# Halves of rows in the first four groups of a two-layer graph network, and layer 0 of groups 5 to 7 moved in the order

### What does this kernel compute?

```python
# x (4096, 256) f32, adj (4096, 4096) int32 of 0 and 1
s = adj @ x[:, 0];  s = where(sum(adj, 1) > 0, s, 0)
x = layernorm(x + relu(x @ w_self.T + s[:, None] * sum(w_neigh, 1)))          # layer 0
mask = adj > 0;  deg = max(sum(mask, 1), 1)
nb = (mask @ x / deg) @ W_nb + b_nb
x = layernorm(x + relu(concat(x @ W_self + b_self, nb) @ W_comb + b_comb))    # layer 1
```

### Which lines change?

The chunks of groups 0 to 3 are cut otherwise: four tiles of columns for half of the rows, eight chunks for rows 0 to 255 of the group and then eight for the rest, each brought by two DMAs. Neighbour sums, their transposes and VectorE's chain run once for each half (two tiles), the sums as 64 matmuls of 256 columns a group. Layer-0 products 10 to 15 (groups 5 to 7) stand earlier in TensorE's list, in other banks, and ScalarE copies them out. Two buffers of x1 change places, and the list of TensorE is rewritten for halves; groups 4 to 7 keep whole chunks.

```diff
-        L0_BANK = {g: work if g == 6 else [L4, L5] for g in range(GROUPS)}
+        L0_BANK = {g: work if g == 5 else acc0 if g == 6 else [L4, L5] for g in range(GROUPS)}
...
-AHEAD = {1: 6, 2: 6, 3: 6}
-SPLIT_BEHIND = {0: (9, 12, 14), 1: (10, 13, 15), 2: (11, 14, 15), 3: (12, 15, 15), 4: (13, 15, 15), 5: (15, 15, 15),
-                6: (15, 15, 15)}
+HALVED = 4
+HI = IW // 2
+HC = CHUNKS // 2
+SPLIT_BEHIND = {0: ((1, 0), (1, 7), (1, 6), (1, 9)), 1: ((1, 14), (2, 3), (2, 5), (2, 9)),
+                2: ((2, 14), (3, 3), (3, 6), (3, 10)), 3: ((3, 15), (4, 3), (4, 9), (4, 12)),
+                4: ((5, 13), (5, 15), (5, 13), (5, 15)), 5: ((6, 15),) * 4, 6: ((7, 15),) * 4}
+TAKE_BEHIND = {(0, 14): 10, (0, 15): 11, (1, 0): 12, (1, 1): 13, (1, 2): 14, (1, 3): 15}
...
+                g, c = chunk // CHUNKS, chunk % CHUNKS
+                if g >= HALVED:
+                    sp.dma_start(stage[slot], adjT[chunk]).then_inc(adj_in[slot], 16)
+                    return
+                for e in range(2):
+                    src = adjT[g * CHUNKS + 2 * (c % HC) + e].rearrange("p (t i) -> p t i", t=CT)
+                    dst = stage[slot][:, e * IW:(e + 1) * IW].rearrange("p (t i) -> p t i", t=CT)
+                    sp.dma_start(dst, src[:, :, c // HC * HI:(c // HC + 1) * HI]).then_inc(adj_in[slot], 16)
...
             def convert(g, c):
                 n = g * CHUNKS + c
-                act.wait_ge(adj_in[slot_of(n)], 16 * len(uses(n)))
-                o = (g * JT + c * CT) * IW
-                nc.scalar.activation(mask8[:, o:o + CT * IW], stage[slot_of(n)], ACT.Sign, saturate=False
-                                     ).then_inc(S["mask_ready"], 1)
+                act.wait_ge(adj_in[slot_of(n)], arrived(n))
+                if g >= HALVED:
+                    o = (g * JT + c * CT) * IW
+                    dst, src = mask8[:, o:o + CT * IW], stage[slot_of(n)]
+                else:
+                    o = (g * JT + c % HC * 2 * CT) * IW
+                    dst = mask8[:, o:o + 2 * CT * IW].rearrange("p (j i) -> p j i", j=2 * CT
+                                                                )[:, :, c // HC * HI:(c // HC + 1) * HI]
+                    src = stage[slot_of(n)].rearrange("p (j i) -> p j i", j=2 * CT)
+                nc.scalar.activation(dst, src, ACT.Sign, saturate=False).then_inc(S["mask_ready"], 1)
...
+            def take_l0(n):
+                g, half = n // 2, n % 2
+                act.wait_ge(S["l0_ready"], n + 1)
+                nc.scalar.copy(l0_32[:, g * GD + half * 2 * D:g * GD + (half + 1) * 2 * D], L0_BANK[g][half][:, :]
+                               ).then_inc(S["l0_late"], 1)
...
+                    if (g, c) in TAKE_BEHIND:
+                        take_l0(TAKE_BEHIND[g, c])
...
             def layer0_products(n):
...
-                if g == 6:
+                if g == 5:
                     pe.wait_ge(S["xT_taken"], 2 * TURNED)
+                elif g == 6:
+                    pe.wait_ge(*((S["wscale_steps"], 1), (S["bias_steps"], 1))[half])
                 elif g == 7:
-                    pe.wait_ge(S["l1_taken"], TPG)
+                    pe.wait_ge(S["l0_taken"], 9 + half)
...
+            copy_sums(0, 0)
+            degrees(0, 0)
...
             for g in range(GROUPS):
-                chain(g)
-                if g == 0:
-                    take_l0(5, 0)
-                    take_l0(5, 1)
-                elif g == 1:
-                    take_l0(7, 0)
-                    take_l0(7, 1)
+                if g >= HALVED:
+                    copy_sums(g)
+                    degrees(g)
+                    chain(g)
+                    neighbour_scale(g)
+                    split_x1(g, 0)
+                    split_x1(g, 1)
+                    take_l1(g, range(TPG))
+                    if g < GROUPS - 1:
+                        close_row(g)
+                    continue
+                if g >= 1:
+                    copy_sums(g, 0)
+                    degrees(g, 0)
+                    take_l1(g - 1, (2, 3))
+                chain(g, 0)
+                if g >= 2:
+                    close_row(g - 1)
+                copy_sums(g, 1)
+                split_x1(g, 0)
+                degrees(g, 1)
+                chain(g, 1)
                 neighbour_scale(g)
-                if g == 0:
-                    take_l0(6, 0)
-                split_x1(g)
-                if g == 0:
-                    take_l0(6, 1)
-                take_l1(g)
-                if 1 <= g < GROUPS - 1:
+                take_l1(g, (0, 1))
+                split_x1(g, 1)
+                if g == HALVED - 1:
+                    take_l1(g, (2, 3))
                     close_row(g)
...
+            def neighbour_sums(g, first, end, h=0):
+                per = 2 * CT if g < HALVED else CT
+                cols = slice(h * HI, (h + 1) * HI) if g < HALVED else slice(0, IW)
+                if g == 0 and h == 0 and first == 0:
                     pe.wait_ge(S["xs_ready"], 2)
                 elif first == 0:
-                    pe.wait_ge(S["comb_taken"], g)
-                for j in range(first, end):
-                    if j % CT == 0:
-                        pe.wait_ge(S["mask_ready"], g * CHUNKS + j // CT + 1)
-                    q = j % 4 * SREP
-                    last = mm(Sb[q:q + SREP, :], xs[:, j * SREP:(j + 1) * SREP],
-                              mask8[:, (g * JT + j) * IW:(g * JT + j + 1) * IW],
+                    pe.wait_ge(S["comb_taken"], part(g, h))
+                for j in range(first * per, end * per):
+                    if j % per == 0:
+                        pe.wait_ge(S["mask_ready"], g * CHUNKS + h * HC + j // per + 1)
+                    q, o = j % 4 * SREP, (g * JT + j) * IW
+                    last = mm(Sb[q:q + SREP, cols], xs[:, j * SREP:(j + 1) * SREP],
+                              mask8[:, o + cols.start:o + cols.stop],
                               start=(j < 4), stop=(j >= JT - 4), tile_position=(0, q))
...
+            def turn_x1(g, p):
+                pe.wait_ge(S["x1_ready"], g * TPG + 2 * p + 2)
+                if p == 0 and g >= 1:
+                    pe.wait_ge(S["l1_taken"], TPG * g)
+                if p == 1 and g == 0:
+                    pe.wait_ge(S["l0_late"], 6)
...
-            neighbour_sums(0, 10, 16)
+            neighbour_sums(0, 5, HC)
             fold_weights()
-            neighbour_sums(0, 16, 20)
+            columns(0, 0)
+            neighbour_sums(0, 0, 2, 1)
             sum_maxima()
             layer0_products(8)
             layer0_products(9)
-            neighbour_sums(0, 20, 26)
+            neighbour_sums(0, 2, 5, 1)
             fold_bias()
-            neighbour_sums(0, 26, JT)
-            for g in range(GROUPS):
-                if g >= 1:
-                    neighbour_sums(g, AHEAD.get(g, 0) * CT, JT)
+            layer0_products(10)
+            layer0_products(11)
+            neighbour_sums(0, 5, HC, 1)
+            def row_until(g, j0, j1):
+                for j in range(j0, j1):
+                    aggregate_row(work, g, j, j == 0, False)
+            def diagonal(g):
+                for k in range(TPG):
+                    y_of(g * TPG + k)
+                    last = aggregate_row(work, g, g * TPG + k, False, k == TPG - 1)
+                last.then_inc(S["row_ready"], 1)
+            layer0_products(12)
+            columns(0, 1)
+            turn_x1(0, 0)
+            for n in range(13, 16):
+                layer0_products(n)
+            layer1_products(0, 0)
+            layer1_products(0, 1)
+            neighbour_sums(1, 0, 4)
+            turn_x1(0, 1)
+            neighbour_sums(1, 4, 6)
+            layer1_products(0, 2)
+            layer1_products(0, 3)
+            neighbour_sums(1, 6, HC)
+            columns(1, 0)
+            pe.wait_ge(S["l0_late"], 4)
+            row_0(0, range(TPG))
+            for g in range(1, HALVED):
+                lower = TPG * g
+                if g >= 2:
+                    row_0(g - 1, (0, 1))
+                    diagonal(g - 1)
+                    row_0(g - 1, (2, 3))
+                neighbour_sums(g, 0, 6, 1)
+                turn_x1(g, 0)
+                begun = 0
+                if g >= 2:
+                    pe.wait_ge(S["own_ready"], TPG * (g - 2) + TPG)
+                    begun = 2
+                    row_until(g, 0, begun)
+                neighbour_sums(g, 6, HC, 1)
+                columns(g, 1)
+                layer1_products(g, 0)
+                layer1_products(g, 1)
                 if g == 1:
-                    layer0_products(14)
-                elif g >= 2:
-                    row_0(g - 1, (0,))
+                    pe.wait_ge(S["l0_late"], 2)
+                row_until(g, begun, lower - 2)
+                turn_x1(g, 1)
+                row_until(g, lower - 2, lower)
+                layer1_products(g, 2)
+                if g + 1 < HALVED:
+                    neighbour_sums(g + 1, 0, HC)
```

(192 more changed lines are left out.)

### Where does the old version spend its time?

How to read it: one execution, slowest core, us unless ns; L and a number is a source line. 1 busy time by engine, 2 the same in 40 slices (tenths; PEclk the granted TensorE clock), 3 DMA queues, 4 the chain that set the end, 5 groups by cost and what they waited for, 6 DMA issues and landing times.

```text
span 359.2 us, 6862 instructions
## 1 busy us (share of the span) xinstructions
PE 340.4 (95%) x2775; PEld 268.6 (75%) x2775; DVE 202.6 (56%) x759; ACT 166.3 (46%) x205; POOL 13.8 (4%) x26
## 2 busy tenths in 40 slices
PE   7988969989999999999999999999999999999992
PEld 4765645756857867876896788678877888888882
DVE  3435694775946746625905650466015999461965
ACT  1435878979697766575673663200011224220200
POOL 8000000000000000000000210000000000000000
PEclk9999998999999999999999999999999999999999
DMA  7999999999999959996994893000000112200110
GB/s 274 410 387 410 410 407 410 404 408 411 407 409 384 388 177 330 343 322 229 328 347 162 292 348 125 1 2 2 0 2 2 59 60 88 89 32 29 47 44 29
DMA packets 23855, 80.88 MB, mean 225 GB/s; under 512 B 2720, under 2 KB 3376, under 8 KB 23824
## 3 DMA queue, kind: packets, MB, share of 16 engines
q1 hardware_dynamic: 21456, 72.16, 52.9%
q0 software_dynamic: 2368, 8.28, 6.1%
HBM read 76.24 MB, written 4.19 MB: 224 GB/s over the span
## 4 chain that ended last, share of the span: by engine, by line
PE 72%; DMA 19%; DVE 4%; ACT 3%; issue 0%; SPq 0%; DVEq 0%
PE work L685 36%; DMA arena<-adjT_dram 19%; PE acc L685 10%; PE L L733 8%; PE L L685 6%; PE T L733 3%; PE S L669 2%; PE T L685 2%; PE S L685 2%; ACT mask L232 2%; PE T L678 1%; PE work L623 1%; PE L L718 1%; PE T L718 1%; DVE yhl L379 0%
## 5 line engine op out<-in xcount | busy, mean ns | idle before, releaser
L685 PE MATMUL work<-yhl,mask 128*128 128x256 f16 x1312 | 147.0, 273 | 0.0
L685 PEld LDWEIGHTS work<-yhl,mask 128*128 128x128 fp8e4 x1312 | 128.4, 98 | 16.4
L232 ACT ACTIVATE mask<-arena 128x1024 fp8e4<-128x1024 int32 x95 | 98.7, 1055 | 47.3 <-DMA arena<-adjT_dram 47.1
L685 PE MATMUL acc<-yhl,mask 128*128 128x256 f16 x384 | 44.4, 273 | 0.0
L685 PEld LDWEIGHTS acc<-yhl,mask 128*128 128x128 fp8e4 x384 | 37.1, 98 | 6.6 <-issue 2.5
L232 ACT ACTIVATE mask<-mask 128x1024 fp8e4<-128x1024 int32 x33 | 34.2, 1055 | 11.1 <-DMA mask<-adjT_dram 11.1
L413 DVE TENSOR_TENSOR x1T_lo<-T,x1T_hi 128x512 f16<-128x512 f32 x8 | 5.5, 692 | 56.3 <-ACT x1T_hi L238 56.3
L278 ACT ACTIVATE mask<-mask,shift,rstd 128x256 f32<-128x256 f32 x20 | 10.4, 589 | 38.8 <-DVE shift L573 38.8
L420 DVE SCALAR_TENSOR_TENSOR yhl<-L,yhl 128x256 f16<-128x256 f32 x24 | 10.2, 424 | 23.8 <-ACT yhl L244 23.7
L669 PE MATMUL S<-mask,xs 128*32 128x512 fp8e4 x256 | 19.2, 382 | 4.4 <-ACT mask L232 4.4
L238 ACT CAST x1T_hi<-T 128x512 f16<-128x512 f32 x8 | 4.6, 577 | 39.4 <-PE T L718 39.4
(11 more groups left out here) (138 smaller groups left out, 353.6 us busy)
## 6 DMA issues: line engine op xcount, KB each, us to landing
arena<-adjT_dram SPq DMA_DIRECT2D x95, 512.0 KB, 7.1
mask<-adjT_dram SPq DMA_DIRECT2D x33, 512.0 KB, 8.2
mask<-xtile_dram POOLq DMA_DIRECT2D x7, 512.0 KB, 7.1
mask<-xT_dram POOLq DMA_DIRECT2D x6, 512.0 KB, 19.2
out_dram<-mask SPq DMA_DIRECT2D x10, 256.0 KB, 2.1
mask<-xtile_dram SPq DMA_DIRECT2D x1, 512.0 KB, 4.0
mask<-wc_dram POOLq DMA_DIRECT2D x1, 512.0 KB, 14.5
out_dram<-spare SPq DMA_DIRECT2D x2, 256.0 KB, 2.4
```

The source lines that it names most:

```text
L232: nc.scalar.activation(mask8[:, o:o + CT * IW], stage[slot_of(n)], ACT.Sign, saturate=False).then_inc(S["mask_ready"], 1)
L685: last = mm(dst, mask8[:, o:o + P], yhl[:, (2 * j + part) * D:(2 * j + part + 1) * D], start=(clear and part == 0), stop=(stop and part == ...
```

### What were the times without the change?

| what | value |
|---|---|
| median of 3 runs (lowest to highest) | 360.93 us (360.05 to 363.81) |
| the profiled execution, own time | 360.97 us |
| its span in the profile | 359.2 us |
| TensorE busy | 340.4 us (95%) |
| VectorE busy | 202.6 us (56%) |
| ScalarE busy | 166.3 us (46%) |
| DMA on the chain that ended last | 19% of the span |

### What happened to the run time?

The edit cost 8.1% of the run time.

Slower: 391.48 us median against 361.38 us, ratio 1.0813 (95% interval 1.0741 to 1.0885). 361.38 us is the median of the kernel before with a fourth run added; each further experiment was measured beside fresh runs of it (medians 360.94 to 361.88 us), and its ratio is against those. The profiled execution took 391.95 us with a span of 390.2 us (before 359.2 us), mean granted clock 0.947 (before 0.994). TensorE is busy 349.6 us and idle 40.6 us; before it was 340.4 and 18.8 us.

The account below looks back on a forecast made before the run. TensorE was taken to bound the kernel; 1.70 + 1.28 + 1.28 + 1.28 + 1.5 = 7.0 us at stake, less 1 to 2 us for narrower matmuls, net about 5.5 us, gave 355.5 us, range 350.5 to 362.

Parts of the forecast that it names:

- its way to the slower side: Groups 0 to 3: 1 KB pieces move slower; at 15%, chunks 12 us late, near 365 us; slower by over 1%: 0.14.
- the sum of the forecast: TensorE's early waits and clock loss, 1.70 + 1.28 + 1.28 + 1.28 + 1.5 = 7.0 us at stake, less 1 to 2 us.
- relief of VectorE: Groups 0 and 1: ScalarE's copies of layer 0 replace VectorE's and take away two TensorE waits of 1.28 us each.
- The central step: Groups 0 to 3: tiles 0 and 1 reach x1 during half 1's arrival; group 0's transpose waits were 1.70 and 1.28 us.
- VectorE has room: A second reciprocal-root chain per group lengthens VectorE's work, but that engine has room; no size given.
- a gain of 1.5 us: Layer 0 after group 0's transpose waits: eight products at lowered clock take 3.28 us, sixteen at full clock 3.63; 1.5 us lost.
- TensorE hardly waits after 105 us: TensorE bounds the kernel and hardly waits outside the first 105 us, so only early idle and clock time can be won.
- The two 1.28 us waits for copies: Second transposes of groups 0 and 1 wait for VectorE's layer-0 copies, 1.28 us each; ScalarE's copies remove both.
- 7.0 us of idle and clock: Early TensorE waits of 1.70, 1.28, 1.28 and 1.28 us plus 1.5 us of clock loss, all at stake.
- The narrower sums: Neighbour sums: 128 more, narrower matmuls cost 1 to 2 us extra, bound 9.6 us; today's 256 take 19.2 us.

### Why was the prediction wrong?

The kernel was forecast at 355.5 us, 1.5% faster; it took 391.48 us where 361.38 was measured before, 8% slower. The main cause is the coming in by halves: 9.6 us are the small pieces that it makes of each transfer, 8.8 us ScalarE standing still between its mask conversions, and 12 us are left for the work done half by half. The three were taken off one after the other, so the sizes hold in this order, and each is good to 2 or 3 us (each run's interval is 0.6%, or 2 us, to either side).

1. **The pieces of 1 KB, 9.6 us of the 30.** With each half-chunk laid together in DRAM (pieces of 4 KB, one DMA a chunk in place of two), the lists of TensorE, VectorE and ScalarE unchanged, the kernel took 381.87 us; with only group 0 so, 382.89 us (one run). So nearly all of it comes with group 0's chunks, and by the traces mostly in the first 25 us: from 5 to 25 us a second queue brings weights and x, and the adjacency's part fell from 3.99 to 2.25 MB. The second chunk reached ScalarE at 21.25 us in place of 11.83, TensorE stood 6.53 us on a neighbour sum in front of products that needed no adjacency, and its granted clock averaged 0.57 from 15 to 30 us. In the kernel before, the same pieces, put in alone, cost 15 us (376.41 us). The prediction named this as its way to the slower side, but as a rate (15% slower, 12 us late, about 365 us). The rate came out (1.50 us a chunk in place of 1.28, 17%), but mending groups 1 to 3, where only the rate acts, gave only 1.0 us more. The step that failed is the place of the cost: the loss of share beside the other queue was not thought of, and the sum of the forecast had no term for the pieces.
2. **ScalarE standing at its new places, 8.8 us.** Its copies and casts stand between mask conversions. Where the work that one needs is not done, no chunk is converted, no buffer comes free and the stream stops: 10.15 us at the first layer-0 copy (ScalarE worked 3.67 of the 15 us from 45 on, the DMA moved 192 GB/s). With these jobs placed later, on top of the 4 KB layout, the kernel went from 381.87 to 373.10 us. A wait far behind goes with it: 5.77 us in group 4, 6.13 us with the 4 KB layout. Moving only group 4's jobs earlier gave 2.0 us, not clear of noise, as the wait went on to group 5; with the earlier groups' jobs mended it shrank to 1.97 us. The prediction counted ScalarE's copies only as relief of VectorE. This step failed: it never asked what stands behind them on the engine that feeds the stream.
3. **The work by halves, the 12 us left at 373.10 us.** The earlier layer-0 products, alone in the kernel before and with ScalarE's copies at late places, change nothing (361.67 us). So far as the two parts of the change add up, what is left belongs to the halves; this is by exclusion, as no run took it away. The central step, that tiles 0 and 1 reach x1 while half 1 is still arriving, failed. In the changed kernel the transposes of half 0's x1 start at 59.70 us, when seven of half 1's eight chunks had long been converted (by 44.7 us), and later than those of the whole group before (51.59 us). In the kernel before, VectorE's list has the weights' and the bias's preparation until 42.0 us, and group 0's sums are done then too. With the 4 KB layout alone half 0's sums were ready at 38.3 us, but its chain stands in the list behind that preparation, which ended at 48.0 us, and the chains ran one behind the other from there:
```profile
38.13 0.16 DVE L375 SCALAR_TENSOR_TENSOR scol<-sparts,ssum 128x2 f32<-128x2 f32 x1
...
47.22 0.42 DVE L546 TENSOR_TENSOR biasb<-acc,biasb 128x256 f32<-128x256 f32 x1 [1.67 <-PE acc L721]
...
48.01 0.88 DVE L428 SCALAR_TENSOR_TENSOR yhl<-wnsum,scol,yhl 128x256 f32<-128x256 f32 x2
...
52.32 0.74 DVE L455 TENSOR_SCALAR spare<-mask,mv,rstd 128x256 f32<-128x256 f32 x2
...
56.25 0.88 DVE L428 SCALAR_TENSOR_TENSOR yhl<-wnsum,scol,yhl 128x256 f32<-128x256 f32 x2
...
60.56 0.73 DVE L455 TENSOR_SCALAR spare<-mask,mv,rstd 128x256 f32<-128x256 f32 x2
```
   A half's chain takes 5.05 us (48.01 to 53.06) and two take 10.1, where the whole group's took 7.9 us in the kernel before:
```profile
44.30 1.67 DVE L379 SCALAR_TENSOR_TENSOR yhl<-wnsum,scol,yhl 128x256 f32<-128x256 f32 x4
...
50.80 1.38 DVE L406 TENSOR_SCALAR spare<-mask,mv,rstd 128x256 f32<-128x256 f32 x4
```
   "VectorE has room" was read from its share of the whole span; on the path to group 0's x1 the order of its list decided. In those 9.7 us from 38.3 to 48.0 it stood idle 4.65 us, waiting for TensorE's part of the preparation; a list with half 0's chain in front of that was not tried. A second visible part is a term that the forecast put at nothing: the neighbour sums are turned once for each half, and TensorE waits each time for VectorE's copy of them. With ScalarE's jobs later (first line) that is 5.4 us in six waits, as in the other kernels with halves; in the kernel before (second line) it is 0.5 us in one:
```profile
PE S L749 <- DVE srow L361: 5.4, 6, 2.5
```
```profile
PE T L678 <- DVE srow L318: 0.5, 1, 0.5
```
   A third is TensorE's 2.81 us wait for group 1's half 0, again in the kernel with ScalarE's jobs later. How the 12 us divide between VectorE's order, TensorE's list and the places left to ScalarE was not isolated.

Point by point, the rest. The forecast counted the clock only as a gain of 1.5 us. It became a loss: of the 31 us of span, 9.2 us are TensorE's own busy time (349.6 against 340.4 us) at a mean granted clock of 0.947 in place of 0.994, and 21.8 us its idle time; with the 4 KB layout and ScalarE's jobs later it was busy 342.0 us at 0.989. That TensorE hardly waits after 105 us was true of the kernel before only: the changed one still waits 5.77 us at 187 us, and nothing is added from 194 us on. The two 1.28 us waits for copies did go, as forecast, yet with the earlier layer-0 products alone that was worth nothing, since products taken from a gap leave it open: 7.0 us of idle and clock were counted as if they could be removed without opening others. The narrower sums were put at 1 to 2 us; they take 18.7 us against 19.2, so that term was nothing.

### What carries over to other kernels?

Before rows are cut into smaller pieces, look at what shares the DMA engines at that moment: a stream of small pieces can lose its share beside another queue, which the steady rate does not show; laying the halves together in DRAM removes that. An engine that frees the buffers of a stream should not be given work that may not be ready; place such work behind the latest item that still serves the reader. A result asked for earlier is only earlier if the engine that makes it is free at that time and has nothing in front of it in its list, so read its list there, not its share of the span.

### What did the runs show of the hardware?

Pieces of 4 KB came at 1.28 us for 512 KB (about 410 GB/s); two DMAs with pieces of 1 KB took 1.50 us (349 GB/s) with the DMA engines no less full (1.10 against 1.03 in the same column). Beside a queue with packets of 3.4 KB on average the same pieces carried 0.45 times the other's bytes, where 4 KB rows had carried 1.03 times. Whether the number of DMAs (two a chunk) has a part in it was not tried apart from the size of the pieces.

Of the clock: with TensorE's 6.53 us wait from 16 us on, the mean granted clock was 0.57 over 15 to 30 us, which means mostly the lower level of 1.2 GHz; with ScalarE's jobs later and the 4 KB layout the kernel's mean was 0.989.
